# Window attention: the first head of each pair gets its band mask in a fused VectorE add-and-minimum instead of a mask matmul

### What is the reference?

```python
def _L1_xattn_ref(query, key, value):            # S = 256, 16 heads, D = 16, w = 128
    ...
    scores = jnp.einsum('bhcid,bhcjd->bhcij', q_c, k_c)
    band = jnp.abs(j - w - i) <= w
    valid = band[None, :, :] & (key_pos >= 0) & (key_pos < S)
    scores = jnp.where(valid[None, None], scores, big_neg)
    probs = jax.nn.softmax(scores, axis=-1)
    out = jnp.einsum('bhcij,bhcjd->bhcid', probs, v_c)
    ...
x = x + _L1_xattn_ref(_layernorm(x, axis=-1), ctx_1024, ctx_1024)
```

### Which lines change?

For the first head of each group the mask product is left out. VectorE's one reduction of 128 x 512 becomes two fused instructions, one for each block of 128 queries: each adds an fp32 mask tile to the scores, times -1, writes the sum back into `ps_s`, and accumulates the minimum, which is the negated maximum. The second head of the group keeps its product and its reduction. VectorE also adds to a new semaphore ahead of the fused pair. The mask tile in SBUF grows from 2 to 4 blocks of 128 columns (zeros where nothing is cut), and its set-up gets two more memsets.

```diff
@@ stage_weights, GpSimd
-                nc.gpsimd.affine_select(out=k.maskf[:, 0], in_=k.zeros[:], compare_op=ALU.is_ge, fill=-BIG, base=0,
+                nc.gpsimd.affine_select(out=k.band[:, 1], in_=k.zeros[:], compare_op=ALU.is_ge, fill=-BIG, base=0,
                                         pattern=[[-1, P]], channel_multiplier=1).then_inc(ids, 1)
-                nc.gpsimd.affine_select(out=k.maskf[:, 1], in_=k.zeros[:], compare_op=ALU.is_ge, fill=-BIG, base=0,
+                nc.gpsimd.affine_select(out=k.band[:, 2], in_=k.zeros[:], compare_op=ALU.is_ge, fill=-BIG, base=0,
                                         pattern=[[1, P]], channel_multiplier=-1).then_inc(ids, 1)
...
-                nc.gpsimd.tensor_copy(k.mask[:], k.maskf[:]).then_inc(ids, 1)
-                pool.wait_ge(ids, 9)
+                nc.gpsimd.memset(k.band[:].rearrange("p (t e) s -> p t e s", t=TT)[:, 0, 0], 0.0)
+                nc.gpsimd.memset(k.band[:, 3], 0.0).then_inc(ids, 1)
+                nc.gpsimd.tensor_copy(k.mask[:], k.band[:, 1:3]).then_inc(ids, 1)
+                pool.wait_ge(ids, 10)
@@ stage_window_attention, dve_max
                     dve.wait_ge(s_done, HEADS * n + h + 1)
-                    nc.vector.tensor_reduce(negmax[:, h], ps_s[:, j].rearrange("p (t s) -> p t s", t=TT), X,
-                                            ALU.max, negate=True).then_inc(max_done, 1)
+                    if j == 1:
+                        nc.vector.tensor_reduce(negmax[:, h], ps_s[:, j].rearrange("p (t s) -> p t s", t=TT), X,
+                                                ALU.max, negate=True).then_inc(max_done, 1)
+                        continue
+                    dve.sem_inc(v_taken, 1)
+                    for t in range(TT):
+                        s = ps_s[:, j, t * S:(t + 1) * S]
+                        m = nc.vector.tensor_tensor_reduce(
+                            out=s, in0=s, in1=k.band[:, 2 * t:2 * t + 2].rearrange("p a s -> p (a s)"), scale=-1.0,
+                            scalar=BIG, op0=ALU.add, op1=ALU.min, accum_out=negmax[:, h, t:t + 1])
+                    m.then_inc(max_done, 1)
@@ pe_scores
                     for t in range(TT):
-                        nc.tensor.matmul(ps_s[:, j, t * S:(t + 1) * S], qst[0:KS, p, h, t * P:(t + 1) * P],
-                                         kst[0:KS, p, h], start=(t == 0), stop=False, skip_group_check=True)
-                    m = nc.tensor.matmul(ps_s[:, j, P:P + S], k.identb[:], k.mask[:].rearrange("p a t -> p (a t)"),
-                                         start=False, stop=True, skip_group_check=True)
+                        m = nc.tensor.matmul(ps_s[:, j, t * S:(t + 1) * S], qst[0:KS, p, h, t * P:(t + 1) * P],
+                                         kst[0:KS, p, h], start=(t == 0), stop=(j == 0 and t == TT - 1),
+                                             skip_group_check=True)
+                    if j == 1:
+                        m = nc.tensor.matmul(ps_s[:, j, P:P + S], k.identb[:], k.mask[:].rearrange("p a t -> p (a t)"),
+                                             start=False, stop=True, skip_group_check=True)
                     m.then_inc(s_done, 1)
@@ xattn_ffn
-        k.maskf = sb("maskf", [P, 2, P])
+        k.band = sb("band", [P, 2 * TT, P])
```

More of the change, by code:

```diff
@@ L988, in stage_window_attention @@
         (ld_cv, rstd_ready, q_normed, q_turned, q_hi, q_rest, q_mid, q_split, q_stored, s_done, max_done,
-         st_done, exp_done, cut_done, pv_done, ot_out, to_done, o_read, x3_ready, va_ready, m_split, tm_done, tm_out, mw, consts) = (
+         st_done, exp_done, cut_done, pv_done, ot_out, to_done, o_read, x3_ready, va_ready, m_split, tm_done, tm_out, mw, consts, v_taken) = (
             sem("c_" + n) for n in (
@@ L992, in stage_window_attention @@
                 "st_done", "exp_done", "cut_done", "pv_done", "ot_out", "to_done", "o_read", "x3",
-                "va", "m_split", "tm_done", "tm_out", "mw", "consts"))
+                "va", "m_split", "tm_done", "tm_out", "mw", "consts", "v_taken"))
         stk = [[sem(f"c_stk{h}{p}") for p in range(2)] for h in range(2)]
```

### Where does the old version spend its time?

One profiled execution on the slowest core, in us unless ns is written; L12 is line 12 of the kernel. 1 busy time (PEld: TensorE's weight loads), 2 busy tenths in 40 slices (PEclk: granted clock), 3 DMA queues, 4 the chain that ended last, 5 costly groups with the idle time before them and its releaser, 6 DMA issues. The chain is left out here.

```text
span 1429.4 us, 24216 instructions
## 1 busy us (share of the span) xinstructions
PE 1144.2 (80%) x6166; PEld 802.4 (56%) x6167; DVE 853.0 (60%) x2033; ACT 409.0 (29%) x755; POOL 620.7 (43%) x798
## 2 busy tenths in 40 slices
PE   4888416899999998278889888888379999999960
PEld 3766204566666665145555555548376777777740
DVE  2656572888888887367777777744582222222217
ACT  1434102212222221024444444442103333333310
POOL 0555431665656665235445554540003444444420
PEclk8999667999999999669999999995559999999985
DMA  5566403101110100135565555512001111111129
GB/s 163 173 216 200 133 3 87 45 23 44 44 43 23 44 0 1 61 94 139 122 146 135 111 135 136 136 41 93 25 8 48 62 62 62 62 62 62 60 60 333
DMA packets 92149, 124.96 MB, mean 87 GB/s; under 512 B 12353, under 2 KB 73666, under 8 KB 92114
## 3 DMA queue, kind: packets, MB, share of 16 engines
q1 hardware_dynamic: 68434, 78.78, 20.8%
q0 software_dynamic: 14080, 32.92, 7.0%
q10 hardware_dynamic: 9600, 12.85, 3.0%
HBM read 86.32 MB, written 37.78 MB: 87 GB/s over the span
## 5 line engine op out<-in xcount | busy, mean ns | idle before, releaser
L1195 DVE TENSOR_REDUCE c_negmax<-c_ps_s 128x2 f32<-128x512 f32 x256 | 164.5, 683 | 53.5 <-PE c_ps_s L1291 53.2
L1801 PE MATMUL e_ps_h<-w,e_xT 128*128 x576 | 185.0, 465 | 1.5 <-ACT e_xT L1721 1.5
L1163 ACT ACTIVATE c_probs<-c_ps_t 128x1024 f32<-128x1024 f32 x128 | 131.0, 1023 | 127.7 <-PE c_ps_t L1303 127.7
L896 PE MATMUL f_ps_h<-guT,b_qT 128*128 128x352 f32 x512 | 163.8, 475 | 3.8 <-ACT b_qT L743 3.7
L1695 POOL DMA_INDIRECT e_x<-x3n,e_idx x72 | 69.8, 969 | 169.9 <-DVE e_idx L1761 165.0
L1316 PE MATMUL c_ps_o<-c_probs,c_va 128*32 128x256 f32 x1024 | 121.1, 385 | 17.9 <-POOL c_probs L1090 17.9
L1801 PEld LDWEIGHTS e_ps_h<-w,e_xT 128*128 128x128 f32 x576 | 104.8, 192 | 49.1 <-issue 4.0
L896 PEld LDWEIGHTS f_ps_h<-guT,b_qT 128*128 128x128 f32 x512 | 97.7, 196 | 58.5 <-issue 10.3
L1761 DVE COPY e_idx<-token 128x1 int32 (+1 forms) x72 | 11.0, 154 | 171.7 <-PE e_ps_x L1790 171.3
L907 PE MATMUL f_ps_d<-dnT,f_hqT 128*128 128x256 f32 (+1 forms) x384 | 97.1, 395 | 19.1 <-DVE x L814 17.2
L1818 PE MATMUL e_ps_y<-w,e_gT 128*128 (+1 forms) x432 | 105.5, 380 | 1.4 <-ACT e_gT L1728 1.4
(11 more groups left out here) (282 smaller groups left out, 2157.4 us busy)
## 6 DMA issues: line engine op xcount, KB each, us to landing
o_y<-expert_out SPq DMA_DIRECT2D x32, 256.0 KB, 4.8
k_parts<-a_kp POOLq DMA_DIRECT2D x16, 384.0 KB, 3.0
c_kst<-k_parts SPq DMA_DIRECT2D x32, 192.0 KB
q_parts<-c_qp SPq DMA_DIRECT2D x16, 384.0 KB, 9.5
c_qst<-q_parts SPq DMA_DIRECT2D x32, 192.0 KB
w<-in_L_ffn_w_dram ACTq DMA_DIRECT2D x8, 704.0 KB, 5.9
a_x<-in_x_dram SPq DMA_DIRECT2D x16, 256.0 KB, 3.9
a_ctx<-in_ctx_dram SPq DMA_DIRECT2D x16, 256.0 KB, 4.7
```

The lines of the kernel that those rows point to most:

```text
L896: a = nc.tensor.matmul(ps_h[:, q, 0:HALF], qT[:, p, t, c], k.guT[:, c, q * HALF:(q + 1) * HALF], start=(c == 0), stop=(c == CH - 1))
L1163: nc.scalar.activation(probs[:, g % 4], ps_t[:].rearrange("p h (t s) -> p h t s", t=TT), ACT.Exp).then_inc(exp_done, 1)
L1195: nc.vector.tensor_reduce(negmax[:, h], ps_s[:, j].rearrange("p (t s) -> p t s", t=TT), X, ALU.max, negate=True).then_inc(max_done, 1)
L1801: m = nc.tensor.matmul(ps_h[:, p, q, 0:EF], xT[:, p, c], w1[:, bass.ds(off + (c * 2 * EF + q * EF), EF)], start=(c == 0), stop=(c == CH - 1))
```

### How long did it take before?

| | |
|---|---|
| time, median of 3 runs | 1433.38 us (1432.61 to 1437.59) |
| profiled execution | 1431.03 us, span 1429.4 us |
| TensorE busy (matmul) | 1144.2 us, 80% |
| VectorE busy | 853.0 us, 60% |
| ScalarE busy | 409.0 us, 29% |
| GpSimd busy | 620.7 us, 43% |
| maximum, L1195 | 256 x 683 ns, 164.5 us |
| mask product, L1291 | 256 x 283 ns, 72.5 us |

### What was predicted before the run?

VectorE was taken to set some 5.5 of 8 groups a step, TensorE 2.5: 1.65 us longer less 0.28 us, net 1.4 us, over 15 steps +20 us, shaded to +17. Forecast 1450 us, range 1433 to 1472.

### What happened to the run time?

New time over old: 1.0074, so slower.

The change made the kernel slower: 1445.11 us median against 1433.56 us, a ratio of 1.0074 with a 95% interval of 1.0050 to 1.0098. One of the five executions of the changed kernel took 1772.37 us at a granted clock of 0.63, where the others had 0.89, and the ratio leaves it out. The profiled execution took 1447.9 us, with a span of 1446.3 us against 1429.4 us.

A forecast was written before the change was run, and what follows sets the result against it.

The forecast's parts named there:

- The direction: Window attention: the change makes the kernel slower, +17 us to 1450 us, with a chance of 0.70 for slower.
- The way to a faster kernel: Window attention: fused pair costs hardly more than the reduction, TensorE sets all 8 groups; 13 us back, 1420 us; faster 0.13.
- The cost of the fused pair: First head of each group on VectorE: +0.20 us for two fused instructions, another 0.1 us for reading out, +0.30 us a group.
- 0.1 us for reading the accumulator: VectorE, first head: if an instruction of its own reads out the minimum, an estimated 0.1 us more for the pair.
- Some 5.5 of 8 groups set by VectorE: Each of 15 window attention steps: VectorE sets some 5.5 groups, TensorE 2.5; 5.5 x 0.30 = 1.65 us longer a step.
- 0.28 us a step back from TensorE: Removed mask product gains TensorE about 0.11 us a group in 2.5 groups of a step: 0.28 us shorter.
- A shading of 3 us: Forecast total lowered from +20 us to +17 us, since later scores also hide some of the added time.

### Why was the prediction right in direction and too large in size?

The main cause: VectorE takes longer over the first head of a group, and in every second step (a step is the work on one batch, eight groups of two heads) the work waits for VectorE. The fused pair holds VectorE 0.73 us where the single reduction held it 0.60 us. With the pair in place and the mask product kept, so that only VectorE's and its semaphore's part of the change was made, the kernel was slower by 0.80% (0.49 to 1.11%), as slow as the whole change with its 0.74% (0.50 to 0.98%). With the product left out and nothing else, it was faster by 0.21% (0.05 to 0.38%).

Steps of two lengths take turns; a step's length is the distance between the reciprocals that end its batch and the batch before. The table has the means in one execution of each kernel, over the first twelve of 15 steps.

| kernel | six shorter steps | six longer steps |
|---|---|---|
| before | 20.41 us | 22.14 us |
| the whole change | 21.61 us | 22.12 us |
| the pair, mask product kept | 21.60 us | 22.11 us |
| three plain reductions, VectorE held 0.16 us longer | 21.55 us | 21.75 us |
| one reduction, the semaphore step added | 20.80 us | 22.09 us |

The shorter steps grew by 1.20 us, the longer ones not at all. In each of these longer steps of the kernel before TensorE waited 0.42 to 1.36 us for the DMA that brings the split maxima, and in none of the shorter ones. That the longer hold falls into this wait is the likely reading; no run tested it.

- **The direction, and that VectorE decides and not TensorE: right, but in every second step only.** A slowdown was forecast, 1450 us in a range of 1433 to 1472, and 1445.11 us were measured. The way to a faster kernel, TensorE as the limit in all groups with 13 us given back, did not hold: leaving the product out alone gave 3 us.
- **The cost of the fused pair, forecast as 0.30 us a group: too large by more than twice.** It was 0.13 us, in one group of eight 0.19 us. The forecast took a pair of 128x256 instructions at its length, 0.84 us, where the ends of instructions in a row overlap (by starts that pair held VectorE 0.67 us); and it added 0.1 us for reading the accumulator. That read is there, at 0.14 us, but is recorded from the same start as the next instruction. The right reading is by starts: a fused instruction of 128x256 took 0.35 us to the start of the second and 0.38 us from there to the reduction, one reduction of 128x512 took 0.60 us.
- **Some 5.5 of 8 groups set by VectorE in all 15 steps: not so.** The forecast read one stretch and took every step to be like it. It was one of the shorter steps, in which VectorE went through groups 2 to 6 without a wait for scores. With the change in groups 1 to 4 alone the kernel was 0.76% slower (0.51 to 1.00%) and the shorter steps grew by 1.22 us, as much as with all eight groups; with it in the other four groups it was 0.25% slower (0.07 to 0.43%) and they grew by 0.36 us. These two do not add up to the whole, and why is open. Averaged over all steps, plain reductions that held VectorE 0.16 us longer in every group cost 7.7 us, and 7.7 / (15 x 0.16) is 3.2 groups' worth a step.
- **0.28 us a step back from TensorE, 4.2 us in all: in keeping with the 3 us (0.7 to 5.4) of the run without the product.** That it is no more has a reason in the trace: where the step turns, TensorE waited 0.62 us for ScalarE's exponential to free the transposed scores' buffer, and without the product it waited 0.74 us, longer by the removed 0.11 us.
- **Left out of the forecast: the semaphore step ahead of the pair.** Alone it gave a ratio of 1.0017 (0.9995 to 1.0038), which does not tell it from nothing. In its trace the maximum started about 0.11 us later behind short instructions, twice in the step read, and the shorter steps took 0.39 us more.

The point was 5 us too high, and the term that failed is the cost of the pair: forecast 5.5 x 0.30 x 15 = 25 us, measured 11.5 us with the pair in place and the product kept. A shading of 3 us and a range that reached down to no change kept the time inside. With the measured 0.13 us the forecast's own sum would give 5.5 x 0.13 x 15 = 10.7 us, and that it comes so near is luck: half of the steps took nothing, and the others grew by 1.2 us and not by 5.5 x 0.13 = 0.7 us.

What stays open: the two sides measured alone, 0.80% and -0.21%, sum to 0.59% where the whole gave 0.74%, within the intervals. The plain hold (0.54% for a little more than the pair's) and the semaphore step (0.17%) sum to 0.71%, in touch with the 0.80% of the pair, and the plain hold alone lengthens the shorter steps nearly as much as the pair does (21.55 and 21.60 us). That leaves little for the write back into `ps_s` or the mask operand, but how the cost divides between the hold, the semaphore step and these is not shown.

The Trainium skill, "Vector Engine (DVE) Microarchitecture Reference", section 5.2, gives built-in VectorE operations 1.0417 ns per column and about 75 ns per instruction after queue overlap. By it two instructions of 256 columns cost an estimated 75 ns more than one of 512. The traces come near it: two plain reductions of 128x256 held VectorE 0.66 us and one of 128x512 0.60 us, 60 ns less. The fused pair's 0.73 us is 0.07 us above the two plain reductions.

The Trainium skill, "VectorE: DVE Perf Modes", section "Two Vector instructions with no wait between them", says that an operation which also writes out its accumulator is two instructions, the main one and a read of the accumulator. The trace agrees: 256 fused instructions, each with a read of about 0.14 us behind it.

### What carries over to other kernels?

Before work moves from TensorE to VectorE, look per group at which of the two waits for the other, not at their busy shares: a share of 60% hid steps in which VectorE went through five groups of eight without waiting for scores. Look at several steps before one is taken for all: here every second one did not grow at all. Price an instruction that stands in a row by the distance of starts, not by its length, and both sides of a comparison in the same way. A product that is taken away where its engine next waits for a third engine is not time won; the wait for the third engine grows by it.

### What did the runs show of the hardware?

- A fused add and minimum of 128x256 with its accumulator, reading and writing PSUM, held VectorE 0.35 us ahead of a second one and 0.38 us ahead of a reduction (medians of 128 each), and the accumulator's read of 0.14 us was recorded from the same start as the next instruction.
- A reduction of 128x32 is recorded at 0.18 us but delayed the next instruction by only 0.10 us.
- An increment of a semaphore between a wait that is already met and a reduction put the reduction's start from 0.11 to 0.22 us behind the start of a short instruction (0.17 us), in the step read. Behind a long one (0.84 us for two normalisations) the distance was 0.67 us with it and without it.
